# Partner columns of the rotary projections made by a 0/1 swap on TensorE instead of by weights, and first-stage inputs packed into four transfers

**Profile.** One profiled execution on the slowest core, in us unless ns is written; L12 is line 12 of the kernel. 1 busy time (PEld: TensorE's weight loads), 2 busy tenths in 40 slices (PEclk: granted clock), 3 DMA queues, 4 the chain that ended last, 5 costly groups with the idle time before them and its releaser, 6 DMA issues.

```text
span 209.9 us, 4179 instructions; the slowest of 8 cores (205.0 to 209.9 us)
## 1 busy us (share of the span) xinstructions
PE 193.0 (92%) x1378; PEld 170.2 (81%) x1378; DVE 155.5 (74%) x386; ACT 110.5 (53%) x367; POOL 113.8 (54%) x126
## 2 busy tenths in 40 slices
PE   7589999989989699999998999999999998989991
PEld 7445666666969699999997999999999997877890
DVE  0454799975459539767858699998999978679854
ACT  2044779886632074336432596777688765146020
POOL 3087476776470629828824368766867882126202
PEclk9985999999999999999999999999999999999998
DMA  5973996000659970582920525988989100000001
GB/s 127 265 186 103 249 283 230 1 0 3 186 187 164 358 291 0 131 301 38 323 114 0 178 75 156 293 207 300 269 230 311 46 2 5 0 0 3 0 0 50
DMA packets 18423, 29.74 MB, mean 142 GB/s; under 512 B 2753, under 2 KB 7394, under 8 KB 18402
## 3 DMA queue, kind: packets, MB, share of 16 engines
q1 hardware_dynamic: 18402, 29.47, 47.5%
HBM read 29.18 MB, written 0.29 MB: 140 GB/s over the span
## 4 chain that ended last, share of the span: by engine, by line
PE 62%; DVE 14%; DMA 10%; POOL 5%; issue 3%; SPq 2%; ACT 1%; POOLq 0%; DVEq 0%
PE scores L92 17%; DMA a_wv_raw<-in_a_wv 6%; PE scores L493 5%; PE bank L1010 5%; DMA p_w<-in_a_w 4%; PE bank L350 4%; PE bank L1407 3%; PE scores L81 3%; PE scores L1909 2%; DVE c_weighted L736 2%; PE scores L1378 2%; PE scores L485 2%; POOL ln_rstd L188 2%; PE scores L715 2%; PE scores L636 2%
## 5 line engine op out<-in xcount | busy, mean ns | idle before, releaser
L425 ACT ACTIVATE a_probs<-scores,a_negmax 128x128 f32<-128x128 f32 x64 | 22.5, 378 | 8.0 <-DVE a_negmax L432 8.0
L1169 POOL TENSOR_TENSOR a_w_lo<-a_w_full,a_w_hi 128x512 fp32r<-128x512 f32 x16 | 21.2, 1324 | 5.1 <-ACT a_w_hi L1159 5.1
L188 POOL TENSOR_TENSOR ln_rstd<-ln_var_eps,minus_half 128x1 f32<-128x1 f32 x12 | 7.0, 585 | 30.8 <-DVE ln_var_eps L136 30.8
L853 POOL TENSOR_TENSOR m_w_lo<-m_w_raw,m_w_hi 128x1024 fp32r<-128x1024 f32 x8 | 19.0, 2379 | 7.6 <-ACT m_w_hi L845 7.1
L415 POOL TENSOR_TENSOR a_scaled<-a_probs,a_factor 128x1024 f32<-128x1024 f32 x8 | 17.4, 2181 | 9.4 <-DVE a_factor L462 9.4
L1241 POOL TENSOR_TENSOR a_normed<-a_probs,a_recip 128x256 f32<-128x256 f32 x16 | 11.4, 710 | 18.0 <-DVE a_recip L1302 18.0
L1262 ACT ACTIVATE a_probs<-scores,a_negmax 128x128 f32<-128x128 f32 x32 | 11.5, 364 | 14.7 <-DVE a_negmax L1291 14.7
L1144 DVE TENSOR_TENSOR a_w_full<-a_w_raw 128x512 f32<-128x512 f32 x16 | 16.6, 1040 | 0.1
L1909 PE MATMUL scores<-ones 128*128 128x128 f32 x104 | 15.1, 295 | 1.1 <-DVE ones L2059 1.1
L1909 PEld LDWEIGHTS scores<-ones 128*128 128x128 f32 x104 | 14.1, 210 | 1.5 <-DVE ones L2059 1.1
L350 PE MATMUL bank<-p_xT,p_w 128*128 128x128 f32 x80 | 12.2, 303 | 3.2 <-DMA p_w<-in_a_w 3.2
(11 more groups left out here) (267 smaller groups left out, 617.8 us busy)
## 6 DMA issues: line engine op xcount, KB each, us to landing
a_w_raw<-in_a_w SPq DMA_DIRECT2D x16, 512.0 KB, 5.7
m_w_raw<-in_m_w SPq DMA_DIRECT2D x8, 512.0 KB, 6.2
a_wv_raw<-in_a_wv SPq DMA_DIRECT2D x8, 512.0 KB, 6.4
a_o_raw<-in_a_wo SPq DMA_DIRECT2D x16, 256.0 KB, 4.2
c_toep<-c_rows_dram SPq DMA_DIRECT2D x1, 2048.0 KB, 11.7
m_w_down<-in_m_down SPq DMA_DIRECT2D x8, 256.0 KB, 4.8
p_w<-in_a_w SPq DMA_DIRECT2D x5, 256.0 KB, 6.6
n_wo<-in_a_wo SPq DMA_DIRECT2D x1, 512.0 KB, 4.9
```

The costliest lines, as they stand in the source:

```text
L425: nc.scalar.activation(probs[:, k % 3, r, :], s_all[k % 2][:, r * T:(r + 1) * T], ACT.Exp, bias=negmax[:, k % 2, r:r + 1], accum_out=sums[ ...
L853: nc.gpsimd.tensor_tensor(w_lo[:, e % RING, :, :], w_raw[:, e % RAW, :, :], w_hi[:, e % RING, :, :].bitcast(F32), ALU.subtract).then_inc(w ...
L1169: nc.gpsimd.tensor_tensor(w_lo[:, h % RING, :, :], w_full[:, h % 2, :, :], w_hi[:, h % RING, :, :].bitcast(F32), ALU.subtract).then_inc(wl ...
```

**Old kernel.**

| | us |
|---|---|
| median of 3 runs | 210.76 (210.23 to 211.52) |
| the profiled execution's own time | 211.72 |
| span of its slowest core, core 3 | 209.9 |
| TensorE busy in that span | 193.0 |
| VectorE busy | 155.5 |
| ScalarE busy | 110.5 |
| GpSimd busy | 113.8 |

**Task.**

```python
def _rope(x, cos, sin):
    x1, x2 = (x[..., ::2], x[..., 1::2])
    o1 = x1 * c - x2 * s
    o2 = x1 * s + x2 * c
    return jnp.stack([o1, o2], axis=-1).reshape(x.shape)
...
q = (x @ Wq).reshape(B, T, H, 2 * DH).transpose(0, 2, 1, 3)
k = (x @ Wk).reshape(B, T, KV, 2 * DH).transpose(0, 2, 1, 3)
...
q1, q2 = (_rope(q1, cos, sin), _rope(q2, cos, sin))
k1, k2 = (_rope(k1, cos, sin), _rope(k2, cos, sin))
...
s1 = jnp.einsum('bhtd,bhsd->bhts', q1, k1) * scale + mask
s2 = jnp.einsum('bhtd,bhsd->bhts', q2, k2) * scale + mask
a1 = jax.nn.softmax(s1, axis=-1)
a2 = jax.nn.softmax(s2, axis=-1)
...
diff = a1 - lam * a2
```

**Modification.** The partner weights go: an item is projected by two matmuls into 128 columns of its bank. VectorE multiplies this result, read twice, by cosines and by signed sines in one operation; TensorE multiplies the sine half by a 0/1 matrix, which exchanges the rows of each pair, into the other half of the bank; VectorE adds that to the cosine half. GpSimd makes the matrix. The sign moves with the sine to the other row of the pair. The masks of a unit are written in a function of their own, ahead of the swap of the previous unit's item; on VectorE the addition moves from behind the rotation to just before the next unit's maxima. Tokens, tables and weights are packed into one tensor, loaded in four transfers: tokens of row 0 with the key weights; tables with the first query weights; the second and third; the fourth with the tokens of row 1 and the value weights.

```diff
@@ -212,58 +213,54 @@
 
     bank = env["bank"]
     Q, kz, V, sign = (env[n] for n in ("Q", "kz", "V", "sign"))
-    w, K, rot = env["p0_w"], env["p0_K"], env["p0_rot"]
+    first, K, rot, swap = env["p0_first"], env["p0_K"], env["p0_rot"], env["swap"]
     NW = REP0 + 1
     ITEMS = B * NW
     EARLY = 3
-    IN_PSUM = 5
-    xT = m.sb("p0_xT", [P, B, DT, T])
-    tables = m.sb("p0_tables", [P, 2 * T + 2])
-    trig, row_mask = tables[:, 0:2 * T].rearrange("p (a t) -> p a t", a=2), tables[:, 2 * T:2 * T + 2]
...
     v_ps = bank[7]
     lam_ps = bank[4]
-    w_in = [m.sem(f"p0_w_in{i}") for i in range(NW + 1)]
-    x_in = [m.sem(f"p0_x_in{b}") for b in range(B)]
-    const_in = m.sem("p0_const_in")
+    W = DT * P
+    at = dict(zip(("x0", "k", "tables", "q0", "q1", "q2", "q3", "x1", "v", "end"),
+                  accumulate((0, DT * T, W, 2 * T + 2, W, W, W, W, DT * T, W))))
+    LOADS = ("x0", "tables", "q1", "q3", "end")
+    trig = first[:, at["tables"]:at["tables"] + 2 * T].rearrange("p (a t) -> p a t", a=2)
+    row_mask = first[:, at["tables"] + 2 * T:at["q0"]]
+    first_in = [m.sem(f"p0_first_in{i}") for i in range(4)]
     lam_in_done = m.sem("p0_lam_in_done")
     lam = m.sem("p0_lam")
     projected = m.sem("p0_projected")
     v_projected = m.sem("p0_v_projected")
     v_done = m.sem("p0_v_done")
     roped = m.sem("p0_roped")
+    swapped = m.sem("p0_swapped")
     added = m.sem("p0_added")
     kz_done = m.sem("p0_kz_done")
-
-    def weights(n, dt, half=0):
-
-        width = 2 * P if n < NW else P
-        at = n * DT * 2 * P + dt * width + half * P
-        return w[:, at:at + P]
-
-    def load(sp, n):
-        part = slice(n * DT * 2 * P, min((n + 1) * DT * 2 * P, DT * (2 * NW + 1) * P))
-        sp.dma_start(w[:, part], inp["a0_w"][:, part]).then_inc(w_in[n], 16)
-
-    def load_x(sp, b):
-        sp.dma_start(xT[:, b, :, :].rearrange("p k t -> p (k t)"), inp["xT"][:, b, :]).then_inc(x_in[b], 16)
+    LOAD_OF = (0, 1, 2, 2, 3)
+
+    def weights(n, dt):
+
+        start = at[("k", "q0", "q1", "q2", "q3", "v")[n]] + dt * P
+        return first[:, start:start + P]
+
+    def xT(b, dt):
+        start = at[("x0", "x1")[b]] + dt * T
+        return first[:, start:start + T]
+
+    def load(sp, i):
+        part = slice(at[LOADS[i]], at[LOADS[i + 1]])
+        sp.dma_start(first[:, part], inp["first"][:, part]).then_inc(first_in[i], 16)
 
     def sync(sp):
-        load(sp, 0)
-        load_x(sp, 0)
-        sp.dma_start(tables[:, :], inp["tables"]).then_inc(const_in, 16)
-        load(sp, 1)
-        load(sp, 2)
+        for i in range(3):
+            load(sp, i)
 
     def sync_rest(sp):
         sp.dma_start(lam_in[:, :], inp["lambdas"]).then_inc(lam_in_done, 16)
-        for n in range(3, NW):
-            load(sp, n)
-        load_x(sp, 1)
-        load(sp, NW)
+        load(sp, 3)
 
     def act(act):
         act.wait_ge(lam, 1)
@@ -273,23 +270,17 @@
 
         dve.wait_ge(projected, i + 1)
         if i == 0:
-            dve.wait_ge(const_in, 16)
+            dve.wait_ge(first_in[1], 16)
         if i >= 2:
             dve.wait_ge(added, i - 1)
-        if i < IN_PSUM:
-            plain, partner = proj_ps[i % 2][:, 0:T], proj_ps[i % 2][:, T:2 * T]
-            nc.vector.tensor_tensor(rot[:, i % 2, 1, :], partner, trig[:, 1, :], ALU.mult)
-            nc.vector.tensor_tensor(plain, plain, trig[:, 0, :], ALU.mult).then_inc(roped, 1)
-        else:
-            nc.vector.tensor_tensor(rot[:, i % 2, :, :], proj_ps[i % 2][:, 0:2 * T].rearrange("p (a t) -> p a t", a=2),
-                                    trig[:, :, :], ALU.mult).then_inc(roped, 1)
+        nc.vector.tensor_tensor(rot[:, i % 2, :, :], proj_ps[i % 2][:, 0:T].unsqueeze(1).broadcast_to([P, 2, T]),
+                                trig[:, :, :], ALU.mult).then_inc(roped, 1)
 
     def add(dve, i):
         b, n = divmod(i, NW)
-        dve.wait_ge(roped, i + 1)
+        dve.wait_ge(swapped, i + 1)
         out = K[:, b, :] if n == 0 else Q[:, b, n - 1, :]
-        plain = proj_ps[i % 2][:, 0:T] if i < IN_PSUM else rot[:, i % 2, 0, :]
-        nc.vector.tensor_tensor(out, plain, rot[:, i % 2, 1, :], ALU.add).then_inc(added, 1)
+        nc.vector.tensor_tensor(out, proj_ps[i % 2][:, T:2 * T], rot[:, i % 2, 0, :], ALU.add).then_inc(added, 1)
 
     def mask_keys(dve, b):
 
@@ -299,11 +290,11 @@
 
     def dve_first(dve):
         rotate(dve, 0)
+        rotate(dve, 1)
         add(dve, 0)
         mask_keys(dve, 0)
-        for i in range(1, EARLY):
-            rotate(dve, i)
-            add(dve, i)
+        add(dve, 1)
+        rotate(dve, 2)
 
     def pe_lambda(pe):
 
@@ -333,7 +324,11 @@
         nc.gpsimd.memset(env["e_const"][:, :], math.e).then_inc(const, 1)
         nc.gpsimd.memset(causal[:, :, :], 0.0).then_inc(const, 1)
         nc.gpsimd.memset(ident_b[:, :], 0.0).then_inc(const, 1)
-        pool.wait_ge(const, 4)
+        nc.gpsimd.memset(swap[:, :], 0.0).then_inc(const, 1)
+        pool.wait_ge(const, 5)
+        pair = swap[:, :].rearrange("p (m a) -> p m a", a=2)
+        nc.gpsimd.affine_select(out=pair, in_=pair, compare_op=ALU.not_equal, fill=1.0,
+                                base=-1, pattern=[[-2, P // 2], [1, 2]], channel_multiplier=1).then_inc(const, 1)
         nc.gpsimd.affine_select(out=causal[:, :, :], in_=causal[:, :, :], compare_op=ALU.is_ge, fill=-1e38,
                                 base=0, pattern=[[0, 4], [-1, T]], channel_multiplier=1).then_inc(const, 1)
         nc.gpsimd.affine_select(out=ident_b[:, :], in_=ident_b[:, :], compare_op=ALU.not_equal, fill=1.0,
@@ -341,31 +336,42 @@
 
     def project(pe, i):
         b, n = divmod(i, NW)
-        pe.wait_ge(w_in[n], 16)
-        pe.wait_ge(x_in[b], 16)
+        pe.wait_ge(first_in[LOAD_OF[n]], 16)
+        if b == 1:
+            pe.wait_ge(first_in[3], 16)
         if i >= 2:
             pe.wait_ge(added, i - 1)
-        for half in range(2):
-            for dt in range(DT):
-                last = nc.tensor.matmul(proj_ps[i % 2][:, half * T:(half + 1) * T], weights(n, dt, half), xT[:, b, dt, :],
-                                        start=(dt == 0), stop=(dt == DT - 1))
+        for dt in range(DT):
+            last = nc.tensor.matmul(proj_ps[i % 2][:, 0:T], weights(n, dt), xT(b, dt), start=(dt == 0), stop=(dt == DT - 1))
         last.then_inc(projected, 1)
 
+    def partners(pe, i):
+
+        pe.wait_ge(roped, i + 1)
+        if i == 0:
+            pe.wait_ge(env["const"], 6)
+        nc.tensor.matmul(proj_ps[i % 2][:, T:2 * T], swap[:, :], rot[:, i % 2, 1, :], start=True, stop=True)\
+            .then_inc(swapped, 1)
+
     def project_values(pe):
-        pe.wait_ge(w_in[NW], 16)
+        pe.wait_ge(first_in[3], 16)
         pe.wait_ge(added, ITEMS)
         for b in range(B):
             for dt in range(DT):
-                last = nc.tensor.matmul(v_ps[:, b * P:(b + 1) * P], xT[:, b, dt, :], weights(NW, dt),
+                last = nc.tensor.matmul(v_ps[:, b * P:(b + 1) * P], xT(b, dt), weights(NW, dt),
                                         start=(dt == 0), stop=(dt == DT - 1))
         last.then_inc(v_projected, 1)
 
 
+    def before(k):
+        return [EARLY - 1] if k == 0 else items.get(k - 1, [])
+
     items = {0: [3], 1: [4], 2: [5, 6], 3: [7], 4: [8], 5: [9]}
 
     return dict(sync=sync, sync_rest=sync_rest, act=act, rotate=rotate, add=add, mask_keys=mask_keys,
                 dve_first=dve_first, pe_lambda=pe_lambda, pool_sign=pool_sign, dve_values=dve_values,
-                pool_const=pool_const, project=project, project_values=project_values, items=items, early=EARLY,
+                pool_const=pool_const, project=project, project_values=project_values, items=items, before=before,
+                partners=partners, early=EARLY,
                 kz_done=kz_done, added=added, v_done=v_done, lam=lam, rows=NW)
 
 
@@ -472,18 +478,24 @@
             nc.vector.tensor_tensor(diff[:, u % 2, :, :], pair[:, :, 0, :], pair[:, :, 1, :], ALU.add)\
                 .then_inc(diff_done, 1)
 
-    def pe_scores(pe, k):
-        b, j = divmod(k, REP0)
+    def banks_of(k):
+        return [s_all[k % 2][:, h * BANK:(h + 1) * BANK] for h in range(2)]
+
+    def pe_mask(pe, k):
         if k == 0:
-            pe.wait_ge(env["const"], 6)
-        pe.wait_ge(p0["kz_done"], b + 1)
-        pe.wait_ge(p0["added"], b * p0["rows"] + j + 2)
-        banks = [s_all[k % 2][:, h * BANK:(h + 1) * BANK] for h in range(2)]
+            pe.wait_ge(env["const"], 8)
+        banks = banks_of(k)
         for h in range(2):
             if k >= 2:
                 pe.wait_ge(exped, R * (k - 2) + R // 2 * (h + 1))
             nc.tensor.matmul(banks[h], ident_b[:, :], causal[:, :, :].rearrange("p a s -> p (a s)"),
                              start=True, stop=False)
+
+    def pe_scores(pe, k):
+        b, j = divmod(k, REP0)
+        banks = banks_of(k)
+        pe.wait_ge(p0["kz_done"], b + 1)
```

(47 more changed lines are left out.)

**Predicted.** Core 3's first 40 us were taken as bound by loads, then from about 24 us by a loop pacing the score units. A gain of 1.5 less 0.4, about 1.1 us, gave 209.6 us, range 207.2 to 212.2.

**Effect.** Run time went up by 1.2%.

The changed kernel took 213.18 us (median of four runs, 212.49 to 213.82) against 210.95 us for the kernel before: ratio 1.0117, 95% interval 1.0078 to 1.0155. It became slower by 2.2 us. In the profiled execution two cores, 3 and 7, end last with a span of 211.8 us.

The account below looks back on a forecast made before the run.

Parts of the forecast that it names:

- the ring: Score units: maxima to rotation end 1.55 us, swap and handover 0.3, scores to next maxima 1.52; about 3.4 to 3.5 us.
- The loads: Start of core 3: 640 KB of partner weights go, so loads end earlier; 1 to 1.5 us off the start.
- TensorE's saving: Each item: four of eight matmul records go, a swap of about 0.29 us comes; TensorE saves about 0.3 us an item.
- The loop: Pace of the eight score units from about 24 us: gains nothing, may lose 0.1 us in each of five units.
- the 0.4 us in the forecast's sum: Amount subtracted from the 1.5 us gain, leaving about 1.1 us.
- a way to the other side: Earlier scores, TensorE idling longer, clock falling on several cores: 3.7 us at worst, 213 us; slower by over 1%: 0.18.

**Why the prediction was wrong.**

**Outcome and cause.** The forecast was 209.6 us, in a range of 207.2 to 212.2; the kernel took 213.18 us, 1.2% more than before. The main cause is the new order of VectorE and TensorE around the swap, the matmul with the 0/1 matrix that makes the partner columns. It has two parts. The swap of the next item (a projected tile of keys or queries) waits for a rotation that stands on VectorE behind the row maxima of a score unit, and the next unit's scores wait for the swap: a ring of 3.55 us a unit. And the masking of the second row's keys was put ahead of the maxima of a unit, where GpSimd's scaling holds it up, 1.72 us instead of 0.42. On one chip the kernel before took 210.74 us and the changed kernel 213.99 us; with the masking moved back behind the maxima it took 211.89 us, and with the ring cut as well (the swap reads the tokens and waits for no rotation, so the true partner values are left out) 209.67 us. In the kernel's whole time the two parts are alike, 2.1 and 2.2 us. On a core whose clock held, the ring is the larger: from the first to the last maxima such a core took 25.89 us, 25.03 us with the masking moved and 23.12 us with both.

**The loads.** The forecast took 1 to 1.5 us off the start, as the weights of the fourth item would end behind 1,409 KB of transfers instead of 1,537 KB and those of the first unit behind 769 KB instead of 1,025 KB. The first maxima came 2.0 us earlier, and with the new loads and the old rotation the kernel took 213.92 us where the one before took 215.87. Mechanism and sign were right; the term was too small. One reading in it was wrong: by the diff the fourth item's weights come with the third transfer, so behind 769 KB, and only the fifth item's with the fourth. On core 3 the fourth item's projection began at 10.27 us without a wait for a load; in the kernel before it began at 13.22 us, after a wait of 0.98 us.

**TensorE's saving.** Half a projection less and a swap more was to save 0.3 us an item. On core 1 the projection came down to 0.55 us until the next instruction's start (25.63 to 26.18 us), but the swap holds the scores back by 0.42 us (27.35 to 27.77 us). Before, on core 3, a projection took 0.99 us (29.39 to 30.38 us). Almost nothing was saved: the shorter projection lies beside the maxima and not in the ring, while the swap lies in it.

**The loop: the step that failed.** The forecast saw the ring, put it at 3.4 to 3.5 us against 3.37 us, and took 0.4 us off the gain for it. Its own terms, 1.55 us from the maxima to the end of the rotation, 0.3 us for swap and hand-over and 1.52 us from the scores to the next maxima, add up to 3.37 us. The ring measured 3.55 us: the first and last term came out as said, and swap and hand-over took 0.48 us (from the rotation's end at 27.29 us to the scores at 27.77 us on core 1). Worse was what the sum was compared with. 3.37 us was the pace of the late units; on core 1 of the kernel before, earlier maxima had come 2.94 us and, behind late ones, 2.81 us after those ahead of them, as there was no swap to make the next scores wait for them. The ring takes that slack from every unit in which it stands. It is a ring of order: by the diff the next unit's scores do not read the item that is being swapped (the unit after that does), they only stand behind its swap on TensorE. And the diff's other move on VectorE, the masking's new place, was not costed at all; it made the unit with two items 4.76 us long, and 3.88 us when undone. From first to last maxima an undisturbed core lost 2.27 us against the 0.4 us in the forecast's sum, which is more than the 2.0 us that the loads gave.

**The clock.** The forecast had a way to the other side, 213 us: earlier first scores, a last load that hardly comes earlier, longer waits of TensorE and a fall of the clock on several cores. The time was met, but by another way: the fourth item no longer waited for its load, and the waits were for the rotation. The clock fell at 26 us, behind a stretch in which TensorE was busy for 2.65 of 3.70 us with a wait of 1.00 us for the rotation, on 3 of 8 cores in the first profile and on 4 of 8 in each of two others. It cost such a core 1.2 us in one unit and more where it lasted. With the waits filled by more mask matmuls it did not fall there on any core, and the kernel still took 217.89 us against 215.87 for the one before; with the masking moved it fell on none of 8 cores in either of two profiles. With the ring cut and the masking left where it was, it fell on 2 of 8, from 27 to 29 us on. In these runs, then, the fall came behind TensorE's waits and stayed away where they were filled or the longest was taken out; why it takes some cores and not others is not shown.

**The masking and GpSimd.** On core 1 the masking (both inputs in SBUF) began 0.84 us after GpSimd's scaling of 2.28 us and ended 0.28 us after its end; with GpSimd idle it took 0.42 us. An addition with one input in PSUM, 0.39 us before it and also beside the scaling, took its usual 0.28 us. The Trainium skill, in "SBUF — State Buffer", section "SBUF: two separate sides", states that a VectorE instruction with two SBUF inputs and a GpSimd instruction that reads SBUF exclude each other: the one that starts first has the shared ports for its whole instruction, and the other waits. This trace agrees (1.72 us against 0.42). The kernel before had such stalls too, at other places: on core 1 the product a_factor, 0.17 us otherwise, took 1.51 us beside GpSimd's c_pairs, and the key addition, with both inputs in SBUF, 0.87 us beside the scaling.

**What stays open.** On an undisturbed core the 2.27 us lost against 2.0 us gained leave 0.3 us; the median core, with the falls of the clock, was 0.8 us late at its last maxima (36.80 against 35.98 us), and the whole kernel 2.2 us. By the start of GpSimd's ln_rstd in each core, the median core was 0.83 us late at the first layer normalisation (53.93 against 53.1 us) and 1.93 us late at the one behind the second attention (181.98 against 180.05). The 1.1 us in between arose in stages that the change doesn't touch; waits for weights (a_w_raw, 3.7 us on core 3 after and none before) show on the cores that ended last. How the lag turns into these waits was not isolated. The two fixes show the same the other way round: together they brought the median core's last maxima 3.0 us forward (37.03 to 34.02 us) and the whole kernel 4.3 us.

**What to carry to other kernels.**

Before work is moved from one engine to another, write down the ring that it closes across engines and add up its hand-overs; compare the sum with the shortest units of the loop, not with its steady pace. Moving a small VectorE instruction ahead of the one that the next engine waits for can cost as much as the main edit; here it did, because it read only SBUF while GpSimd was at work. And test two parts of a change apart and together: here each fix alone only came level (ratios 1.0036 and 0.9985 to the kernel before), and both together beat it (0.9943).

**What was not expected of the hardware.**

A VectorE instruction of 0.42 us took 1.72 us beside a GpSimd instruction that had begun earlier, while VectorE additions with an input in PSUM ran at 0.28 us beside the same one. The other way round, GpSimd's scaling took 2.28 us where it began within a VectorE difference of SBUF operands (19.71 us, the difference from 19.55 us) and 1.89 us where it did not (17.21 us). The granted clock of TensorE fell from 1.00 to 0.53 on some cores and not on others, at the same place of the program, with the same busy time before (2.65 of 3.70 us on core 1, which kept it, and on core 3, which lost it).
